# Third graph's spread, ranks, one-hot and pick moved among the first feed-forward chunks, with other steps of the layers placed anew

### What is the reference?

```python
def gat_layer(x, adj, W, a_self, a_neigh, b):
    feat = jnp.einsum('nf,hfo->hno', x, W)
    ...
    e = e + MASK_VAL * (1.0 - adj)[None, :, :]
    alpha = jax.nn.softmax(e, axis=-1)
    out = jnp.einsum('hnm,hmo->hno', alpha, feat) + b[:, None, :]
    ...
    return jax.nn.elu(out)
# per graph: gat_layer with W0 [8, 256, 128], then gat_layer with W1 [8, 1024, 128]
x = x + xattn(ctx_512, layernorm(x), ...)              # x [4, 1024, 1024]
# feed-forward of y = layernorm(x), added to x
logits = (y @ Wr + br)[..., 0]
weights, idx = jax.lax.top_k(logits, 128)
h = jax.nn.gelu(y[tokens] @ W1 + b1, approximate=False) # W1 [1024, 4096]
out_l = h @ W2 + b2
out = x + y.at[tokens].add(softmax(weights) * out_l)
```

### Which lines change?

- The third graph's `pe_spread`, ranks, one-hot, `pe_pick`, `dve_chosen` and `dve_tokens` leave the last graph's slots and stand at chunks 0 to 6; its tokens are gathered, summed, normed and turned at chunks 12 and 13 (before: at 3 and 5). The bases of its tiles 4 to 7 (`act_base`, the store `sp_base`) move to chunks 1 and 2, and 5 and 6.
- In the last graph's slots, VectorE's tiles stand at slots 1, 2, 4 and 5 and the norms at 3 and 6 (before: tiles at 1 to 4, norms at 2 and 4). In graphs 1 and 2 the norms stand at 3 and 4.
- The list steps (`pe_list`, `dve_list`, `dve_place_rows`) stand in slot 1, ahead of the tiles; contexts are turned ahead of the squares on ScalarE; the squares of the weights are spread otherwise over the first graph's slots.
- The contexts of the first two graphs' tokens are turned (`f.pe_turned`) within the last slot, and their high and low parts made ahead of that slot's exponent.
- The load of the second half of the last graph's `x` (2 MB, `sp_x`) goes from chunk 4 to chunk 9, that of each first half from slot 6 to slot 7. The last graph's ranks go from chunks 18 to 21 to chunks 21 to 24, and what follows them by one to three chunks.
- `twice` has two buffers, so GpSimd's gathers of graph 1 are issued ahead of `pool_places` of graph 0.

The diff, cut to its core:

```diff
@@ -409,7 +409,7 @@
...
     BLOCKS = 2 * FIRST
-    EVAC, LISTS, SHARES, ROWS = NF + 1, NF - 3, NF, NF + 4
+    EVAC, LISTS, SHARES, ROWS = NF + 1, NF - 2, NF + 1, NF + 4
@@ -799,14 +799,18 @@
...
-    BASE_AT = {3: (0, 1), 4: (2, 3), 5: (4, 5), 6: (6, 7)}
+    BASE_AT = {4: (0, 1), 5: (2, 3, 4), 6: (5, 6, 7)}
+    BASE_AT_LAST = {4: (0, 1), 5: (2, 3)}
+    TILES_AT = {1: (0, 1), 2: (2, 3), 3: (4, 5), 4: (6, 7)}
+    TILES_AT_LAST = {1: (0, 1), 2: (2, 3), 4: (4, 5), 5: (6, 7)}
+    NORMS_AT, NORMS_AT_LAST = (3, 4), (3, 6)
+    BOUNDS_AT = {0: (0, 1, 2, 3), 3: (4, 5), 4: (6,), 5: (7,), 7: (8, 9)}
     LEADS_AT = {(0, 0): (2, 0), (0, 1): (2, 2), (0, 2): (2, 4), (0, 3): (2, 6),
...
     RANKS_AT = {5: range(0, 3), 6: range(3, 6), 7: range(6, NT)}
-    RANKS_AT_LAST = {5: range(0, 4), 6: range(4, NT)}
@@ -1100,10 +1104,10 @@
...
             e.wait_ge(argmax_out, (b + 1) * 16)
-            if b:
-                e.wait_ge(slot_in, b * (NT * 16))
+            if b >= 2:
+                e.wait_ge(slot_in[b % 2], b // 2 * (NT * 16))
             for t in range(NT):
-                e.indirect_dma_start(out=twice[:, t:t + 1], out_offset=None, in_=argmax_dram[b],
+                e.indirect_dma_start(out=twice[:, b % 2, t:t + 1], out_offset=None, in_=argmax_dram[b],
                                      in_offset=bass.IndirectOffsetOnAxis(ap=argmax[:, t:t + 1], axis=0)
@@ -1357,10 +1361,10 @@
...
                         sp_rows(e, b, 2)
-                    if b and S - 1 in BASE_AT:
-                        for t in BASE_AT[S - 1]:
+                    if b:
+                        for t in (BASE_AT_LAST if b == B - 1 else BASE_AT).get(S - 1, ()):
                             s.sp_base(e, b - 1, t)
-                    if b and S == 6:
+                    if b and S == SLOTS - 1:
                         s.sp_x(e, b, halves=(0,))
@@ -1384,31 +1388,30 @@
...
             def beside(e, n):
-                if n == FG:
+                for b, at in ((B - 2, {4: 5, 6: 6}), (B - 1, {0: 21, 2: 22, 4: 26, 6: 27})):
+                    for t in at:
+                        if n == at[t]:
+                            s.sp_base(e, b, t)
+                            s.sp_base(e, b, t + 1)
+                if n == 9:
                     s.sp_x(e, B - 1, halves=(1,))
-                if n in (17, 18, 21, 22):
-                    t = 2 * (17, 18, 21, 22).index(n)
-                    s.sp_base(e, B - 1, t)
-                    s.sp_base(e, B - 1, t + 1)
             f.sp(e, beside)
...
         def gpsimd(e):
-            def x1(b, next_weights=None):
+            def x1(b):
...
                 s.pool_x1(e, b, range(NT // 2))
-                if next_weights:
-                    e.wait_ge(next_weights, 32)
-                elif b + 2 < B:
+                if b + 2 < B:
                     pool_rows(e, b + 2)
...
             pool_rows(e, 0)
+            pool_twice(e, 1)
             pool_places(e, 0)
-            pool_twice(e, 1)
             for b in range(B):
@@ -1424,9 +1427,13 @@
...
                 f.pool_added(e, b)
+            e.wait_ge(f.w2_in[FG - 1], 16)
+            for par in y_out:
+                e.wait_ge(par, B * (CT // 2 * 16))
+            s.pool_x1(e, B - 1, range(NT // 2))
             f.pool_tokens(e, 2)
-            e.wait_ge(f.w2_in[FG - 1], 16)
-            x1(B - 1, f.w1_in[FG - 1])
+            e.wait_ge(f.w1_in[FG - 1], 32)
+            s.pool_x1(e, B - 1, range(NT // 2, NT))
             f.pool_tokens(e, B - 1)
@@ -1525,76 +1532,66 @@
...
                         dve_present(e, b + 1)
-                    if S == 1 and not b:
+                    if S == 1 and b + 1 < B:
                         dve_list(e, b + 1)
...
                         dve_lead(e, *lead)
-                    if (b, S) in ARGMAX_AT and not b:
+                    if (b, S) in ARGMAX_AT:
                         dve_argmax(e, ARGMAX_AT[b, S])
                     if b:
-                        if 1 <= S < 5:
-                            s.dve_tile(e, before, 2 * S - 2)
-                            if S == 1 and not last:
-                                dve_list(e, b + 1)
-                                dve_place_rows(e, b + 1)
-                            if (b, S) in ARGMAX_AT:
-                                dve_argmax(e, ARGMAX_AT[b, S])
-                            s.dve_tile(e, before, 2 * S - 1)
-                        if S == 2:
-                            s.dve_norm(e, before, 0)
-                        if S == 4:
-                            s.dve_norm(e, before, 1)
-                        for t in (RANKS_AT_LAST if last else RANKS_AT).get(S, ()):
+                        for t in (TILES_AT_LAST if last else TILES_AT).get(S, ()):
+                            s.dve_tile(e, before, t)
+                        for h in range(2):
+                            if S == (NORMS_AT_LAST if last else NORMS_AT)[h]:
+                                s.dve_norm(e, before, h)
+                        for t in () if last else RANKS_AT.get(S, ()):
                             s.dve_rank(e, before, t)
-                        if S == 7 - last:
+                        if S == SLOTS - 1 and not last:
                             s.dve_onehot(e, before)
-                        if S == 7 and last:
-                            s.dve_chosen(e, before)
-                            f.dve_tokens(e, before)
                     if (b, S - b) in ARGMAX_AT:
...
                             f.dve_weights(e)
+                            f.dve_turned(e, 0)
+                            f.dve_turned(e, 1)
                         dve_layer1(e, b, S)
...
                 graph(b)
-            f.dve_turned(e, 0)
-            f.dve_turned(e, 1)
             e.wait_ge(y_out[0], B * (CT // 2 * 16))
-            TILES_AT = (7, 8, 9, 10, 12, 13, 14, 15)
-            LAST_RANKS_AT = (18, 18, 19, 19, 20, 20, 21, 21)
+            FFN_TILES_AT = (8, 9, 10, 11, 15, 16, 17, 18)
...
                     e.wait_ge(y_out[1], B * (CT // 2 * 16))
-                if n == 3:
+                for b, first in ((B - 2, 1), (B - 1, 21)):
+                    if n in range(first, first + NT // 2):
+                        s.dve_rank(e, b, 2 * (n - first))
+                        s.dve_rank(e, b, 2 * (n - first) + 1)
+                    if n == first + 4:
+                        s.dve_onehot(e, b)
+                    if n == first + 5:
+                        s.dve_chosen(e, b)
+                        f.dve_tokens(e, b)
+                if n in FFN_TILES_AT:
+                    t = FFN_TILES_AT.index(n)
+                    if t == NT // 2:
+                        e.wait_ge(f.fx_lo, 2 * (B - 1))
+                    s.dve_tile(e, B - 1, t)
+                if n == 12:
                     f.dve_sum(e, 2)
-                if n == 5:
+                if n == 13:
                     f.dve_turned(e, 2)
-                if n == TILES_AT[0]:
-                    e.wait_ge(f.fx_lo, 2 * (B - 1))
-                for t in range(NT):
-                    if n == TILES_AT[t]:
-                        s.dve_tile(e, B - 1, t)
-                if n == 11:
+                if n == 14:
                     s.dve_norm(e, B - 1, 0)
-                if n == 16:
+                if n == 19:
                     s.dve_norm(e, B - 1, 1)
-                for t in range(NT):
-                    if n == LAST_RANKS_AT[t]:
-                        s.dve_rank(e, B - 1, t)
-                if n == 22:
-                    s.dve_onehot(e, B - 1)
-                if n == 23:
-                    s.dve_chosen(e, B - 1)
-                    f.dve_tokens(e, B - 1)
-                if n == 27:
+                if n == 29:
                     f.dve_sum(e, B - 1)
-                if n == 28:
+                if n == 30:
                     f.dve_turned(e, B - 1)
@@ -1643,46 +1640,43 @@
...
                         act_high0(e, g, c)
+                    if S == GS - 1 and b + 1 < B:
+                        act_turned(e, b * NQ + 2)
+                    if S == SLOTS - 1 and b + 1 < B:
+                        act_turned(e, b * NQ + 3)
                     if S == 0 and b:
...
                         squares_behind(b, S - 1)
-                    if S == GS - 1 and b + 1 < B:
-                        act_turned(e, b * NQ + 2)
-                    if S == SLOTS - 1 and b + 1 < B:
-                        act_turned(e, b * NQ + 3)
-                    if b and S in BASE_AT:
-                        for t in BASE_AT[S]:
+                    if b:
+                        for t in (BASE_AT_LAST if b == B - 1 else BASE_AT).get(S, ()):
                             s.act_base(e, b - 1, t)
+                    if not b:
+                        for i in BOUNDS_AT.get(S, ()):
+                            act_bound_weights(e, i)
                     if S == SLOTS - 1 and b == B - 1:
-                        f.act_weights(e)
                         f.act_tokens(e, 0)
                         f.act_tokens(e, 1)
```

(70 more changed lines are left out.)

### What did one profiled run look like?

The page is one execution under the profiler, slowest core; times in us unless marked ns, Lnnn a source line. Parts: engine busy times, 40 slices in busy tenths (PEclk is TensorE's granted clock), DMA queues, the critical chain, the costliest instruction groups (busy, mean ns, idle before and its releaser), DMA issues.

```text
span 781.1 us, 10822 instructions
## 1 busy us (share of the span) xinstructions
PE 655.1 (84%) x3760; PEld 564.3 (72%) x3760; DVE 544.9 (70%) x1075; ACT 391.9 (50%) x666; POOL 163.6 (21%) x139
## 2 busy tenths in 40 slices
PE   0005797988899699968896999999999999999994
PEld 0004675876687578855785998899998898989893
DVE  8967695899875898298742699795557775445442
ACT  4446466754554365513553547654555445454540
POOL 0326323337613650341131200002000100000000
PEclk9999799989998999998998999999999999999998
DMA  8943058366569865998999967877756666565611
GB/s 272 315 160 115 1 165 349 134 134 153 160 220 298 201 171 211 296 238 256 371 336 281 265 215 230 285 259 256 262 167 199 206 189 204 168 198 176 196 48 57
DMA packets 117770, 164.38 MB, mean 210 GB/s; under 512 B 8274, under 2 KB 88274, under 8 KB 117716
## 3 DMA queue, kind: packets, MB, share of 16 engines
q1 hardware_dynamic: 107988, 136.41, 52.5%
q0 software_dynamic: 9728, 27.30, 15.5%
HBM read 136.39 MB, written 27.30 MB: 210 GB/s over the span
## 4 chain that ended last, share of the span: by engine, by line
PE 54%; DVE 14%; DMA 8%; ACT 2%; issue 2%; SPq 0%; POOL 0%; POOLq 0%; ACTq 0%; DVEq 0%
PE ps L767 22%; PE ps L751 22%; PE ps L1016 6%; DVE bn L248 3%; DVE ps L250 3%; DMA layer_rows<-y 3%; DMA x<-layer_rows,index 3%; DMA fw<-in_L_ffn_W_dram 3%; PE ps L965 2%; DVE diag L326 1%; PE ps L304 1%; DVE y L1034 1%; DVE hT_lo L995 1%; PE ps L347 0%; DVE diag L278 0%
## 5 line engine op out<-in xcount | busy, mean ns | idle before, releaser
L767 PE MATMUL ps<-fxT_hi,fw_hi 128*128 128x256 f32 x512 | 146.6, 286 | 9.3 <-DVE fw_lo L582 9.3
L767 PE MATMUL ps<-fxT_lo,fw_hi 128*128 128x256 f32 x512 | 145.2, 284 | 0.0
L767 PE MATMUL ps<-fxT_hi,fw_lo 128*128 128x256 f32 x512 | 145.0, 283 | 0.0
L767 PEld LDWEIGHTS ps<-fxT_hi,fw_hi 128*128 128x128 f32 x512 | 98.4, 192 | 12.8 <-DVE fw_lo L582 10.0
L1016 PE MATMUL ps<-w_hi,hT_hi 128*128 128x512 f32 x256 | 107.0, 418 | 0.0
L711 ACT ACTIVATE hid<-ps,fb 128x256 f32<-128x256 f32 x64 | 30.3, 473 | 150.9 <-PE ps L767 150.9
L582 DVE TENSOR_TENSOR fw_lo<-fw,fw_hi 128x1024 fp32r<-128x1024 f32 x64 | 78.3, 1224 | 38.7 <-ACT fw_hi L690 38.6
L1016 PE MATMUL ps<-w_lo,hT_hi 128*128 128x512 f32 x256 | 103.8, 406 | 0.0
L1016 PE MATMUL ps<-w_hi,hT_lo 128*128 128x512 f32 x256 | 103.4, 404 | 0.0
L751 PE MATMUL ps<-fw_lo,hid_hi 128*128 128x512 f32 x256 | 102.1, 399 | 0.0
L751 PE MATMUL ps<-fw_hi,hid_hi 128*128 128x512 f32 x256 | 100.9, 394 | 0.0
(11 more groups left out here) (225 smaller groups left out, 1249.6 us busy)
## 6 DMA issues: line engine op xcount, KB each, us to landing
fw<-in_L_ffn_W_dram SPq DMA_DIRECT2D x128, 512.0 KB, 4.6
xa<-in_x_dram SPq DMA_DIRECT2D x32, 512.0 KB, 5.1
x<-in_x_dram SPq DMA_DIRECT2D x8, 2048.0 KB, 11.7
out_dram<-x SPq DMA_DIRECT2D x32, 512.0 KB, 5.7
layer_rows<-y SPq DMA_DIRECT2D x16, 512.0 KB, 5.9
x<-in_L_xattn_W_dram SPq DMA_DIRECT2D x8, 512.0 KB, 7.5
cs<-in_ctx_dram SPq DMA_DIRECT2D x16, 256.0 KB, 3.2
y<-in_L_xattn_W_dram SPq DMA_DIRECT2D x2, 512.0 KB, 7.6
```

The costliest lines, as they stand in the source:

```text
L767: ins = e.matmul(ps[:, j % 2, at], w1s[w][:, j % 2, kk], fxT[x][:, kk, at], start=(kk == 0 and i == 0), stop=(kk == KD - 1 and i == 2))
```

### How long did it take before?

| | us |
|---|---|
| median of 3 runs | 782.1 |
| lowest, highest | 781.84, 783.45 |
| time of the profiled execution | 783.01 |
| span of the profiled execution | 781.1 |

### Faster or slower?

Run time went down by 1.4%.

| | us |
|---|---|
| before, median (lowest to highest) | 781.97 (781.72 to 783.45) |
| changed, median (lowest to highest) | 771.56 (769.07 to 772.87) |
| ratio, 95% interval | 0.9859 [0.9836, 0.9883] |
| profiled execution of the changed kernel: time, span | 769.07, 767.2 |

The changed kernel is 1.4% faster, some 10.4 us by the medians. The profiled execution is the fastest of its four, so its trace shows 13.9 us less span than that of before.

What follows compares the result with a forecast made beforehand. The prediction took TensorE to carry the kernel, idle in the last graph's slots and the first feed-forward chunks. It summed 7 + 2 + 1 + 5 - 1 = 14 us of gain to 768 us, range 757 to 778 us.

Steps and rivals of the forecast that it cites:

- the last graph's slots: Last graph's slots: TensorE waits there for VectorE, so moving ranks, one-hot and copies away wins 7 us plus 2 us.
- turning tokens inside the last slot: Last graph's last slot: turning the tokens within it gives 1 us.
- the first feed-forward chunks: Start of the feed-forward part: 5 us won as the 2 MB load leaves, 1 us lost to base stores.
- the first three graphs: List steps, norms and squares in graphs 1 and 2 were taken as even, with no gain or loss.
- 7 us of idle time: Last graph's slots: of TensorE's idle 10.2 us, 7 us are won once VectorE has about 32 us of work.
- 2 us of clock: Last graph's slots: 2 us won on TensorE for a clock that falls less often.
- no more than the idle 10.2 us could be won: Last graph's slots: spread and pick on TensorE only move, so its idle 10.2 us caps the gain.
- a load of 2 MB leaves the burst: Feed-forward start, at the 9.3 us wait for the weights' low part: the 2 MB load leaves, 5 us won.
- 2 MB of stores that enter: Feed-forward part, a little later: 2 MB of base stores enter with DMA share already 1.03, 1 us lost.
- a mere move: Spread and pick on TensorE leave the last graph's slots but only move, so they win nothing themselves.
- No cost of the ranks beside chunks 1 to 4: Feed-forward part: ranks cost nothing, since the last graph's ranks already run beside chunks with TensorE busy 105.00 of 105.00 us.

### Why the prediction came near in sum and missed in its terms

The prediction said 768 us by 14 us of gain: 9 us in the last graph's slots, 1 us by turning tokens inside the last slot, 4 us in the first feed-forward chunks, and nothing in the first three graphs. Measured were 771.6 us, 10.4 us below before. That the sum came within 4 us is in part luck: the slots gave more than was reckoned and the first three graphs gave what was put at nothing, while the chunks and the turning, forecast to win 5 us, lost time.

**The main cause.** The kernel is faster because the third graph's eight ranks, one-hot, spread and pick left the last graph's slots, where TensorE stood waiting for VectorE. With that move alone on the old kernel the time was 774.7 us (ratio 0.9882 [0.9846, 0.9917]); with the move undone in the changed kernel, the stores and the 2 MB load that go with it included, and all else kept it was 782.0 us against 782.5 us (0.9987 [0.9971, 1.0003]). So the move carries 7.7 to 10.4 us of the 10.4 us. With the move alone, TensorE's waits in that stretch fell by 3.4 us for an earlier slot (6.4 to 3.0 us) and by the 3.5 us for the logits' diagonal ahead of the spread.

**The last graph's slots: right mechanism, too small.** The prediction took 7 us of idle time and 2 us of clock, because TensorE had been idle for 10.2 us from 335 to 387 us. With the move alone, the stretch from the third graph's last slot to the first GELU fell by 16.4 us (85.8 to 69.4 us). The idle term was 7.2 us (13.2 to 6.0 us), as said. TensorE's busy time fell by 9.2 us besides. The pick that moved away is 2.0 us of it and the spread 2.4 us: it took 2.9 us in the old slots; in its new place it runs while ScalarE loads its table ahead of the first GELU, 1.9 us, in place of twelve matmuls of the next chunk, 1.4 us. The other 4.8 us go with a granted clock of 0.95 instead of 0.90. Without the moved work that is 12.0 us, where the prediction took 9 us and held that no more than the idle 10.2 us could be won. Its 2 us for the clock was the mis-sized term: here an engine that waits less is also busy for less time. The same 64 matmuls of layer 1 show it, of the old kernel and then of the one with the move alone (count | busy us, mean ns | idle us before):

```profile
L1016 PE MATMUL ps<-w_hi,hT_hi 128*128 128x512 f32 x64 | 28.1, 439 | 0.0
```

```profile
L1018 PE MATMUL ps<-w_hi,hT_hi 128*128 128x512 f32 x64 | 25.0, 390 | 0.0
```

What a wait does to the clock is seen in the changed kernel's feed-forward part (stretches; PE busy is the first number behind the length, PEclk the third from the end):

```profile
395.00:400.00 5.00, 4.20 (x24) 3.31 (x23) 0.82 (x3) 0.00 (x0) 0.00 (x0) 1.00 1.06 215
400.00:405.00 5.00, 0.00 (x0) 0.00 (x0) 0.00 (x0) 0.92 (x1) 0.00 (x0) 0.72 1.05 361
405.00:410.00 5.00, 3.55 (x16) 3.56 (x17) 4.80 (x7) 2.26 (x5) 0.00 (x0) 0.50 1.09 351
410.00:415.00 5.00, 5.00 (x25) 4.42 (x23) 4.70 (x8) 4.41 (x6) 0.00 (x0) 0.76 0.92 273
```

TensorE has nothing from 399 to 406 us, and the work after the gap begins at a granted clock of 0.50, the level of 1.2 GHz. The Trainium skill (TensorE: Matmul & The Clock Gate, Part 1) calls the throttled state the default one, which activity releases; the trace agrees, with 0.50 after 7.2 us of waiting.

**The first chunks: the step that failed.** The prediction counted 5 us won, because a load of 2 MB leaves the burst there, and 1 us lost to 2 MB of stores that enter, 4 us in sum. Nothing was won: TensorE's wait for the weights' low part was 9.3 us before and is 9.9 us now, and from the first GELU to the end the part became 7.5 us longer (386.6 to 394.1 us). The rows of the whole part and of its first 80 us, of before, of the changed kernel, and with four of its stores cut from 1024 to 64 columns (length, then PE busy first; the last three are PEclk, DMA share, GB/s):

```profile
394.50:781.10 386.60, 366.88 (x2315) 329.67 (x2313) 236.60 (x375) 192.96 (x272) 24.27 (x18) 0.98 0.67 208
394.50:474.50 80.00, 70.67 (x446) 63.86 (x445) 51.06 (x83) 41.19 (x59) 14.68 (x8) 0.96 0.91 260
```

```profile
373.10:767.20 394.10, 373.17 (x2343) 335.32 (x2341) 247.98 (x397) 197.61 (x276) 24.26 (x20) 0.97 0.69 217
373.10:453.10 80.00, 70.11 (x429) 63.43 (x428) 51.13 (x72) 38.72 (x54) 14.69 (x10) 0.91 1.02 310
```

```profile
374.30:763.60 389.30, 371.15 (x2343) 333.19 (x2341) 247.90 (x397) 197.98 (x276) 25.43 (x20) 0.98 0.70 218
374.30:454.30 80.00, 74.87 (x471) 67.44 (x470) 55.83 (x80) 41.10 (x56) 15.08 (x10) 0.96 0.98 291
```

TensorE's idle time grew by 1.2 us and its busy time by 6.3 us. Of the busy time 3.1 us are moved work: the pick now stands between chunks (1.7 us), and twelve matmuls of the second chunk (1.4 us) fall behind the first GELU, because the spread runs ahead of them. The prediction took spread and pick as a mere move, which is right for the sum, but each part's own figure has to carry them. The other 3.2 us go with a lower clock, as far as the rows tell: over the first 80 us of the part the granted clock was 0.96 before and 0.91 in the changed kernel (the second row of each pair).

The mis-sized term is the cost of the stores. With them cut short the wait fell from 9.9 to 5.1 us, the clock of the first 80 us was 0.96 again, and the part took 389.3 us. So they cost 4.8 us in the traces and 2.9 us by the median times (771.6 to 768.7 us), where 1 us was counted. Against the 9.3 us of before, the 5.1 us also say that the departed load freed some 4 us, near the 5 us that were counted; the stores took it back. The chain of waits of the changed kernel shows what that looks like (start us, us, what; L296 is the issue of such a store, on SyncE):

```profile
370.94 13.38 DMA fw<-in_L_ffn_W_dram
...
393.96 2.58 SPq L296
...
396.58 2.37 SPq L296
...
399.05 10.53 DMA fw<-in_L_ffn_W_dram
...
418.21 21.48 DMA fw<-in_L_ffn_W_dram
```

One weight load of 512 KB takes 4.9 us in the median of the run. Here it takes 10.5 to 21.5 us, and the one from 399 us stands behind two stores that took 5.0 us to issue in the same queue. A long landing isn't a mark of the stores alone: the old kernel's chain has one of 20.4 us from 399.8 us on. The Trainium skill (DMA: Bandwidth & Descriptors, Issuing engines are not separate DMA queues) says that transfers of all engines end up on the same 16 DMA engines and interleave; the trace agrees: from 340 to 425 us the queue of the loads and stores took 73.5% of their time and that of GpSimd's gathers 26.9%.

No cost of the ranks beside chunks 1 to 4 was seen, as the prediction said, but no run takes them away alone: with them in place the wait halved when only the stores were cut, and what the rest of it comes of is open. Two of the moved bases on ScalarE stand in the chain above, with 2.3 us from 386.4 us on.

**Turning the tokens inside the last slot: a loss in place of the 1 us.** From the last slot's first matmul to the first matmul of the feed-forward part it takes 10.2 us in the kernel with the move alone, which turns the tokens behind the slot, and 11.5 us in the changed kernel, which turns them inside:

```profile
362.24 0.39 PE L1011 MATMUL ps<-b1s,b_rows 128*128 128x512 f32 x1
...
372.06 0.40 PE L788 MATMUL ps<-ident,below 32*128 32x32 f32 x2 [2.24 <-DVE fxT_lo L573]
372.39 0.58 PE L767 MATMUL ps<-fxT_hi,fw_hi 128*128 128x256 f32 x1
```

```profile
354.90 0.39 PE L1013 MATMUL ps<-b1s,b_rows 128*128 128x512 f32 x1
...
365.82 0.60 PE L788 MATMUL ps<-ident,below 32*128 32x32 f32 x2 [3.29 <-DVE fxT_lo L573]
366.35 0.58 PE L767 MATMUL ps<-fxT_hi,fw_hi 128*128 128x256 f32 x1
```

The slot and its turning matmuls keep TensorE busy for 7.6 us in both, and the wait for the tokens' low part is 1.1 us longer. The four other kernels that turn inside, with the third graph's work moved, took 11.2 to 11.5 us. The kernels differ in other steps too, so this is read from traces; no run moves the turning alone.

**The first three graphs: not even, but two effects that offset each other.** ScalarE now makes the contexts' high part ahead of the squares, and spreads the weights' squares otherwise; with that order undone the kernel took 777.0 us, 5.5 us more. Against it, the norm at slot 3 of the second and third graph stands in front of layer 0's sums on VectorE, and TensorE waits 13.4 us there for layer 0's exponents; with the norm back at slot 2 that wait was 2.9 us, another of 6.9 us came, and the kernel took 767.3 us, 4.3 us less than changed. The earlier gathers of indices did nothing (772.3 us without them). Beside the moved work all these steps and the turning together were worth 3.1 us (774.7 to 771.6 us, with intervals that overlap), and without it 0.5 us.

**What stays open.** The old ScalarE order costs 5.5 us beside the moved ranks, while all these steps together were worth 0.5 us without the move. In the kernel with the move undone the last `y` of the third graph came at 305.0 us, 3.7 us before that of the old kernel, but its first GELU at 393.0 us, only 1.5 us earlier. The slots didn't lose the earlier start: up to the first matmul of the last one it had grown to 6.1 us (369.8 against 375.9 us). From there to the first matmul of the feed-forward part that kernel took 17.6 us and the old one 14.1 us. Its last slot holds the pick and the turning both, and some of its matmuls ran at the slow level. No run takes the turning out of it, so its share isn't shown.

### What carries over to other kernels?

When work leaves an engine that others wait for, price the idle time and the clock that comes back with it: here 7.2 us of idle time brought 4.8 us of faster busy time. Price work that moves next to a stretch with a full DMA by its bytes too: 2 MB of stores cost 4.8 us of waiting in the traces. When two moves meet in one stretch, compare the waits before, after, and with one of them taken out: 9.3, 9.9 and 5.1 us here hide a load that freed some 4 us and stores that took it back. And read each moved step by what stands ahead of it and behind it in its new slot: one norm, put behind late tiles and ahead of the next layer's sums, cost 4.3 us, some 40% of the whole gain.

### What did the runs show of the hardware that was not expected?

- In four kernels with the same program up to there, the first graph's slots ended between 147.5 and 151.2 us. A landmark early in a trace carries some 4 us of spread, so a difference there wants a run of its own.
- Where the DMA was full (a share of 1.04 and 325 GB/s from 380 to 425 us), a 512 KB load that lands in 4.9 us in the median took up to 21.5 us, and two stores took 5.0 us to issue.
- A run of matmuls with 256 columns starts one every 0.12 us at the full clock and one every 0.21 us at the slow level, so the 24 matmuls of the first chunk took 5.2 us in the changed kernel (366.4 to 371.6 us) and 3.1 us in the old one.
